# A new order of work on every engine, and a float32 neighbour product, in a two-layer graph kernel

## The diff under test

The calls of every engine are put in another order, by one list for the first pair, one for pairs 1 to 6, and one for the last. Besides the order:

- The supports of batches 0 to 3 stand ahead of the first pair's layer 1, with banks and weighted inputs of their own (`support_bank`, `weighted`); x of batches 2 and 3 is read from `x_early`. Adjacencies 2 and 3 are loaded sooner. Moments and bias of batches 0 and 1 are worked out one by one.
- The neighbour product takes `ms` and `e` as float32, in one matmul a tile; `am_hi`, `am_lo`, `msg_hi`, `msg_lo` and their operations go.
- The squares among the distance features are made by ScalarE (high part), with VectorE taking the low part; the factor -0.5 sits in the constants.
- The update of the last gate is scaled by 4 (`tail_gate`, `tail_o`), which takes one GpSimd operation out; the norm's epsilon is scaled as well. `tz` has two buffers.
- Channel vectors go from VectorE to GpSimd; filters and gate weights are split in pieces; two of six chunks of later x go from VectorE to ScalarE; the logarithm is taken of numerator and denominator apart.

```diff
+        def support_bank(n):
+            return bank_y if n == 1 else bank_p[1] if n == 2 else bank_s
+        def rows_of(n):
+            return x_early[n - 2] if n in (2, 3) else x_rows[n % 2]
+        def weighted(n):
+            return y_out[1] if n in (1, 3) else xt
...
             def tail_x(b):
                 pool.tensor_tensor(xd[b % 2][:], x1t[b // 2 % 2][:, b % 2, :], nn[:], ALU.subtract).then_inc(S["xd_done"], 1)
-                pool.wait_ge(S["xd_done"], b + 1)
-                pool.tensor_tensor(nn[:], x1t[b // 2 % 2][:, b % 2, :], nn[:], ALU.add).then_inc(S["xs_done"], 1)
...
+                act.activation(features(0)[:, :, :, 2], s, ACT.Square)
+                act.activation(features(1)[:, :, :, 1], s, ACT.Square).then_inc(S["shi_done"], 1)
...
-            def main_am_high(b, t):
-                act.activation(am_hi[:, b % 2, t, :], e[:, b % 2, t, :], ACT.Copy).then_inc(S["amhi_done"], 1)
...
-            def main_am_low(b, t):
-                dve.tensor_tensor(am_lo[:, i, t, :], e[:, i, t, :], am_hi[:, i, t, :].bitcast(F32), ALU.subtract
-                                  ).then_inc(S["amlo_done"], 1)
...
             def front_support(n):
                 pe.wait_ge(S[f"adj_in{n % 4}"], 16 * (n // 4 + 1))
                 pe.wait_ge(S["xt_done"], n + 1)
-                if n % 2:
-                    pe.wait_ge(S["y1_done"], T * n)
-                elif n > 2:
+                if n == 3:
+                    pe.wait_ge(S["y1_done"], T)
+                elif n % 2 == 0 and n > 2:
                     pe.wait_ge(S["nmlo_done"], n - 2)
-                elif n == 2:
+                elif n > 3:
                     pe.wait_ge(S["y1_done"], T * n)
...
             def nmp(b, t):
-                pe.wait_ge(S["amlo_done"], T * b + t + 1)
                 k = i * T + t
-                ins = passes((bank_s if i else bank_y)[:], msg_hi[:, k, :], msg_lo[:, k, 0:128], am_hi[:, i, t, :],
-                             am_lo[:, i, t, :], start=t == 0, stop=t == T - 1)
+                pe.wait_ge(S["am_done"], T * b + t + 1)
+                ins = pe.matmul((bank_s if i else bank_y)[:], ms[:, k, 0:128], e[:, i, t, :], start=t == 0, stop=t == T - 1)
...
             pe.wait_ge(S["zeros_done"], 1)
-            keep_clock(10)
+            keep_clock(2)
...
             front_support(0)
-            keep_clock(3)
+            keep_clock(2)
+            keep_clock(2)
             front_support(1)
-            pe.wait_ge(S["prep_ident"], 16)
-            keep_clock(10)
-            front_x1t(0, bank_d[0])
-            front_x1t(1, bank_d[1])
-            pe.wait_ge(S["pad_done"], 2)
+            front_support(2)
+            front_support(3)
+            front_x1t(0)
+            front_x1t(1)
```

TensorE's list of a middle pair, before and after, at its start:

```diff
                 main_conv1(a)
-                main_msg(a)
                 main_conv1(b)
+                main_msg(a)
                 main_msg(b)
-                if more:
-                    front_support(c)
+                front_support(c)
+                tail_rows(pa)
                 main_factors(a)
-                product(k, P10, 0)
-                if k > 0:
-                    tail_rows(pa)
+                main_factors(b)
+                product(k, P00, 0)
+                product(k, P00, 1)
+                product(k, P00, 2)
                 dist(a, 0)
...
```

More of the change, by code:

```diff
@@ L144, in build @@
         prep.close()
-        e, am_lo = over("e", "am_lo", [128, 2, T, N])
-        am_hi = sb("am_hi", [128, 2, T, N], F32R)
+        e = sb("e", [128, 2, T, N])
+        sb("steps_room", [128, 2, T, N])
         prep = ExitStack()
@@ L341, in step @@
                 pa, pb = a - 2, b - 2
-                more = k < PAIRS - 1
+                tail_x(pa)
                 sums(a)
-                if k > 0:
-                    tail_x(pb)
+                tail_x(pb)
                 sums(b)
-                if more:
[L348 to L356, removed]
+                front_pow_norm(c)
+                front_xt(d)
+                tail_pow(k)
+                front_pow_norm(d)
                 conv_x(k, 0)
                 conv_x(k, 1)
[L359 to L367, removed]
-                step(k)
+                if k < PAIRS - 2:
+                    front_xt(c + 2)
+                front_pow_rstd(k + 3)
+            for k in range(1, PAIRS - 1):
+                step(k)
+            tail_x(B - 4)
+            sums(B - 2)
+            tail_x(B - 3)
+            sums(B - 1)
+            tail_pow(7)
+            conv_x(PAIRS - 1, 0)
+            conv_x(PAIRS - 1, 1)
+            tail_x(B - 2)
             tail_x(B - 1)
@@ new lines, in _ @@
+            front_squares(3)
+            filter_high(4)
+            squares_ahead(2)
+            relu(0, h, "h_done")
+            features_high(0)
+            relu(0, h_hi, "hhi_done")
+            relu(1, h, "h_done")
+            relu(1, h_hi, "hhi_done")
+            tanh_table()
+            signals_high(0)
+            factor_a(0)
+            squares_ahead(3)
+            front_tanh(3)
+            signals_high(1)
+            main_exp(0, 0)
+            main_exp(0, 1)
+            squares_ahead(4)
@@ new lines, in _ @@
+            filter_high(5)
+            factor_a(1)
+            msg_relu(0)
+            squares_ahead(5)
+            gru_high(1)
+            main_exp(0, 2)
+            conv_shared(0)
+            msg_relu(1)
+            main_exp(0, 3)
+            main_exp(1, 0)
+            main_exp(1, 1)
+            main_exp(1, 2)
+            gru_high(2)
+            front_x1(2)
+            front_x1(3)
+            conv_high(0)
+            nmp_high(0)
+            main_exp(1, 3)
+            tanh_table()
@@ L545, in step @@
+            conv_high(1)
+            tail_h(0)
+            logs(2)
+            front_x1t(2)
+            tail_r(0)
+            nmp_high(1)
+            tail_h(1)
+            tail_n(0)
+            tail_z(0)
+            front_x1t(3)
             def step(k):
@@ L615, in step @@
                 nmp_high(b)
-                tail_n(a)
-                if more:
-                    front_x1t(d, bank_d[0])
-                tail_z(a)
-                if k == 0:
-                    logs(2)
-                    tanh_table()
-            for k in range(PAIRS):
-                step(k)
+                front_x1t(d)
+            for k in range(1, PAIRS - 1):
+                step(k)
+            tail_r(B - 3)
+            relu(B - 2, h, "h_done")
+            tail_n(B - 3)
+            relu(B - 1, h, "h_done")
@@ new lines, in _ @@
+            tail_z(B - 3)
+            relu(B - 2, h_hi, "hhi_done")
+            relu(B - 1, h_hi, "hhi_done")
+            features_high(PAIRS - 1)
+            msg_relu(B - 2)
+            factor_a(B - 2)
+            main_exp(B - 2, 0)
+            factor_a(B - 1)
+            msg_relu(B - 1)
+            signals_high(B - 2)
+            signals_high(B - 1)
+            main_exp(B - 2, 1)
+            main_exp(B - 2, 2)
+            main_exp(B - 2, 3)
+            tail_out(B - 4, 7)
+            tail_out(B - 3, 7)
@@ L626, in _ @@
+            main_exp(B - 1, 0)
+            conv_shared(PAIRS - 1)
+            main_exp(B - 1, 1)
+            main_exp(B - 1, 2)
+            nmp_high(B - 2)
+            main_exp(B - 1, 3)
+            conv_high(B - 2)
+            conv_high(B - 1)
+            tail_h(B - 2)
+            tail_r(B - 2)
+            tail_n(B - 2)
+            nmp_high(B - 1)
+            tail_z(B - 2)
+            tail_h(B - 1)
             tail_r(B - 1)
+            tail_n(B - 1)
             tail_z(B - 1)
-            tail_n(B - 1)
@@ new lines, in fill_pads, with fill_factors @@
+            def fill_pads():
+                for buf in (h_lo, h_hi):
+                    v = buf[:].bitcast(F32).rearrange("p a g b c -> p (a g b) c")
+                    dve.memset(v[:, :, 0:LEFT], 0.0)
+                    dve.memset(v[:, :, LEFT + 128:COLS], 0.0).then_inc(S["pad_done"], 1)
+            def fill_factors():
+                for i in range(2):
+                    dve.memset(da[i][:].bitcast(F32), 0.0).then_inc(S["rows_zero"], 1)
+                    dve.memset(db[i][:].bitcast(F32), 0.0).then_inc(S["rows_zero"], 1)
@@ new lines, in _ @@
+            main_features(0)
+            front_y1(2)
+            factor_b(0)
+            front_stats(2)
+            filter_low(1)
+            main_h_low(0)
+            main_h_low(1)
+            main_sums_low(0)
+            front_factor(3)
+            filter_low(2)
+            filter_low(3)
+            front_y1(3)
+            front_stats(3)
+            filter_low(4)
+            front_moments(3, 4)
+            main_sums_low(1)
+            factor_b(1)
+            main_am(0, 0)
+            main_am(0, 1)
@@ new lines, in _ @@
+            filter_low(5)
+            conv_u0(0)
+            series_of(2)
+            main_am(0, 2)
+            conv_u1(0)
+            main_am(0, 3)
+            main_am(1, 0)
+            front_bias(3)
+            main_am(1, 1)
```

(243 more changed lines are left out.)

720 lines of the change are left out of this document (366 added, 354 removed).

## The program it belongs to

```python
# layer 0
support = adj @ (artanh(|x|) * x / |x|)
x = layernorm(x + project(tanh(|support|) * support / |support|))
# layer 1 (xc is x transposed)
h = relu(bn1(conv1(xc)))                       # 1 tap
x_conv = relu(bn2(conv2(h)) + xc).T            # 17 taps
s = x @ w_se.T + b_se                          # 3 features
A = exp(-(|s_n|^2 + |s_m|^2 - 2 s_n.s_m)) * adj
msg = relu(x @ w_msg.T + b_msg)
x_nmp = A @ msg                                # the neighbour product
r, z, n = GRU gates of [x_conv, x_nmp] and x   # sigmoid, sigmoid, tanh
x = layernorm(x + (1 - z) * n + z * x)
```

## The kernel as it stood

| what | value |
|---|---|
| time, median of three | 501.59 us |
| time of the profiled execution, its span | 503.84 us, 501.9 us |
| TensorE (PE) busy | 436.4 us, 87% |
| VectorE (DVE) busy | 392.8 us, 78% |
| ScalarE (ACT) busy | 299.9 us, 60% |
| GpSimd (POOL) busy | 195.2 us, 39% |
| mean granted TensorE clock | 0.939 of full |
| `am_hi` by ScalarE, line 461, 64 times | 40.3 us |
| `am_lo` by VectorE, line 849, 64 times | 43.1 us |
| zeros by TensorE, line 1273, 23 products | 23.2 us |
| first and last eviction of the even batch's neighbour sum | at 99.0 and 473.7 us |

### One profiled run, no edit

One profiled execution on the slowest core, in us unless ns is written; L12 is line 12 of the kernel. 1 busy time (PEld: TensorE's weight loads), 2 busy tenths in 40 slices (PEclk: granted clock), 3 DMA queues, 4 the chain that ended last, 5 costly groups with the idle time before them and its releaser, 6 DMA issues.

```text
span 501.9 us, 7687 instructions
## 1 busy us (share of the span) xinstructions
PE 436.4 (87%) x2598; PEld 375.3 (75%) x2598; DVE 392.8 (78%) x954; ACT 299.9 (60%) x731; POOL 195.2 (39%) x148
## 2 busy tenths in 40 slices
PE   8597883987999899998999799979999899959960
PEld 3374883867997789777978798869978797759850
DVE  5743798768987888968896998698878889678753
ACT  6326845566847665665656674857477566647442
POOL 3305521925360734245532554162616423341232
PEclk9977997898999989998999999998999899979995
DMA  8650105020042005100222013200420010001001
GB/s 323 232 193 13 43 0 210 1 84 1 23 147 85 0 3 164 49 40 0 89 82 84 1 35 135 86 0 22 148 84 2 0 44 1 0 0 44 1 1 42
DMA packets 10118, 31.50 MB, mean 63 GB/s; under 512 B 1120, under 2 KB 1888, under 8 KB 7904
## 3 DMA queue, kind: packets, MB, share of 16 engines
q1 hardware_dynamic: 10080, 31.02, 18.0%
HBM read 26.82 MB, written 4.19 MB: 62 GB/s over the span
## 4 chain that ended last, share of the span: by engine, by line
PE 49%; DVE 29%; issue 7%; POOL 7%; ACT 6%; DMA 1%; POOLq 0%; SPq 0%; ACTq 0%; DVEq 0%
PE bank_p L1190 10%; PE bank_s L1107 6%; POOL xt L264 4%; PE bank_q L1190 4%; PE bank_d L1205 3%; PE bank_p L1092 2%; DVE xd L909 2%; DVE am_lo L849 2%; PE bank_q L1092 2%; PE bank_q L1268 2%; DVE y L746 2%; PE bank_p L1094 2%; PE bank_p L1093 2%; PE bank_q L1094 2%; PE bank_q L1093 2%
## 5 line engine op out<-in xcount | busy, mean ns | idle before, releaser
L1107 PE MATMUL bank_s<-xt,adj_sb 128*128 128x128 f32 x512 | 63.2, 284 | 6.0 <-DVE y L746 6.0
L1107 PEld LDWEIGHTS bank_s<-xt,adj_sb 128*128 128x128 f32 x512 | 61.7, 201 | 7.3 <-issue 7.3
L296 POOL TENSOR_TENSOR xd<-x1t,nn 128x512 f32<-128x512 f32 x16 | 23.0, 1437 | 104.7 <-ACT nn L509 104.7
L457 ACT ACTIVATE e<-bank_d 128x512 f32<-128x512 f32 x64 | 37.1, 596 | 29.5 <-PE bank_d L1205 29.4
L461 ACT ACTIVATE am_hi<-e 128x512 fp32r<-128x512 f32 x64 | 40.3, 629 | 16.5 <-DVE e L844 16.3
L264 POOL TENSOR_TENSOR xt<-x_rows,art 128x512 f32<-128x512 f32 x16 | 31.4, 1960 | 32.7 <-PE bank_s L1107 29.1
L844 DVE TENSOR_TENSOR e<-e,adj_sb 128x512 f32<-128x512 f32 x64 | 43.6, 681 | 0.0
L849 DVE TENSOR_TENSOR am_lo<-e,am_hi 128x512 fp32r<-128x512 f32 x64 | 43.1, 682 | 0.0
L270 POOL TENSOR_TENSOR norm<-ss,pow_half 128x4 f32<-128x4 f32 x16 | 20.0, 1248 | 56.4 <-ACT squares L405 56.4
L289 POOL TENSOR_TENSOR cv<-u,x1t 128x512 f32<-128x512 f32 x16 | 22.0, 1392 | 46.0 <-DVE u L861 46.0
L1190 PE MATMUL bank_q<-h_hi,conv_hi 128*128 128x260 f32 (+1 forms) x168 | 28.0, 292 | 5.0 <-issue 5.0
(11 more groups left out here) (259 smaller groups left out, 1293.6 us busy)
## 6 DMA issues: line engine op xcount, KB each, us to landing
adj_sb<-in_adj_t SPq DMA_DIRECT2D x16, 1024.0 KB, 5.7
x_rows<-in_x SPq DMA_DIRECT2D x16, 256.0 KB, 2.6
out<-y_out SPq DMA_DIRECT2D x16, 256.0 KB, 6.1
x_ahead<-in_x SPq DMA_DIRECT2D x6, 512.0 KB, 10.0
w_st<-in_w_conv SPq DMA_DIRECT2D x1, 1088.0 KB, 8.2
gru_st<-in_w_gru SPq DMA_DIRECT2D x1, 576.0 KB, 18.3
x_early<-in_x SPq DMA_DIRECT2D x2, 256.0 KB, 5.9
bms<-in_b_ms SPq DMA_DIRECT2D x1, 264.0 KB, 14.9
```

The lines of the kernel that those rows point to most:

```text
L296: pool.tensor_tensor(xd[b % 2][:], x1t[b // 2 % 2][:, b % 2, :], nn[:], ALU.subtract).then_inc(S["xd_done"], 1)
L457: act.activation(e[:, b % 2, t, :], bank_d[t % 2][:], ACT.Exp, scale=2.0).then_inc(S["exp_done"], 1)
L1107: last = pe.matmul(bank_s[:, tile(t)], adj_sb[n % 4][:, j, tile(t)], xt[:, j, :], start=j == 0, stop=j == T - 1)
```

## Forecast, written ahead of the run

TensorE was taken as the bound, with the float32 product adding 13 us on it. Net gains of 17 us at the start, 2.5 in the middle and 2 at the end took 501.6 to about 481 us, 80% range 468 to 496.

## On the chip

The edit saved 9.4% of the run time.

The kernel after takes 454.05 us (median of 4 runs, 452.97 to 455.28), the kernel before 501.62 us on the same chip: a ratio of 0.9059, 95% interval 0.9025 to 0.9093, so 47.6 us off. The profiled execution's span fell from 501.9 to 451.1 us, and the mean granted TensorE clock rose from 0.939 to 0.979.

A forecast was written before the change was run, and what follows sets the result against it.

The forecast's parts named there:

- The direction: Whole kernel: faster by over 0.5%, chance 0.87; within 0.5%, 0.05; slower, 0.08.
- the pace-setter: Middle of the kernel: TensorE sets the pace, busy 48.63 us in a stretch of 52 us.
- the float32 product: Every neighbour tile: 0.90 us instead of 0.70, adding 1.6 us a pair on TensorE, 13 us in all.
- the splits taken off VectorE and ScalarE: Weighted adjacency: 43.1 us leave VectorE and 40.3 us ScalarE, paying only through waits.
- the sum for the middle pairs: Six middle pairs: less idle time against the dearer product, gaining 0.4 us each, 2.5 us together.
- 2 of the 3.4 idle us per pair to go: Middle pairs: lighter engines, moved squares and earlier output rows remove 2 us of TensorE's 3.4 us idle per pair.
- The start: First pair: earlier begin, two supports of 3.6 us moved out and 5 us less waiting, 17 us in all.
- 5 us earlier: First pair's own work, begun at 46.37 us before: should begin some 5 us earlier with three banks and four supports in a row.
- The end: Kernel's end: the second GpSimd operation of 1.82 us leaves the chain, about 2 us gained.

## Review

### Why the prediction was right and wrong

The prediction said 481 us (468 to 496; its own terms add up to 480); 454.05 us were measured. The direction and the pace-setter were right: TensorE sets the pace, and the float32 product adds work on it, 1.3 us a pair by the trace where 1.6 us were forecast. It also held that the splits taken off VectorE and ScalarE count only through waits: with the float32 product alone, in the old order, the two engines had 79 us less work and the kernel took 501.17 us against 502.7.

**The main cause.** Half of the 47.6 us come from one small thing, the new update of the last gate: with that alone, in the old order, the kernel took 479.53 us against 503.47. Nearly all of it is the GpSimd addition that the update makes needless: taken away with z still in one buffer, it gave 479.99 us against 502.13. The addition had stretched two VectorE operations that ran beside it at six borders between pairs, from 0.68 to 1.80 us and from 0.18 to 1.29 us, and TensorE waited behind both. The other half lies in the first and the last pair: the update, the new squares and the float32 product together, in the old order, gave 478.64 us, and the kernel after with the old order put back in its six middle pairs 454.64 us. How this half splits between the order there and the smaller changes at the start (filters in pieces, channel vectors on GpSimd, the logarithms) was not tested.

**The step that failed** is the sum for the middle pairs, "2 of the 3.4 idle us per pair to go", less 1.6 us for the product, 0.4 us each and 2.5 us in all. Measured: 3.15 us each (53.45 to 50.30), 18.9 us in all. A pair is counted here from the transposes of its first batch's distance factors to those of the next pair. Three things were wrong in the sum.

- It put the GpSimd addition in the chain at the kernel's end alone, for about 2 us. The same addition stands in every pair's border, twice. For a pair's first batch, VectorE's update beside it took 1.80 us, z on ScalarE waited 2.08 us for that, and TensorE's convolution of the next pair's second batch waited 0.81 us for r behind z, a wait that the forecast had no term for. For the second batch, a copy among the distance features took 1.29 us beside it. The features came 4.8 us behind the messages, and 3.7 us with the addition gone; TensorE's wait for them fell from 2.24 to 1.15 us. The forecast took this wait as one for lighter engines and moved squares to cut. With the new squares alone the features still came 4.55 us behind the messages, and the kernel took 499.5 us against 502.7. With z in two buffers alone the wait for r went and the features stayed at 4.8 us: 491.46 us against 502.13.
- It left the clock out. Some middle pairs of the kernel before had a mean granted clock of 0.97, and such a pair took 54.15 us where one at 1.00 took 52.57. With the waits shortened, every middle pair has 1.00. This is 53.45 less 52.6, some 0.85 us a pair.
- It took the idle time of TensorE from the busy share. Idle fell by 2.6 us a pair, and the product added 1.3 us, yet the busy time of a pair at full clock rose only from 49.19 to 49.45 us. So about 1 us a pair went out of the busy time as well. Where it went stays open; a record's end is modelled and may cover short stalls, which no run here sets apart.

**The start** was forecast at 17 us and gave 23.4 up to pair 1. The first convolution starts at 42.8 us in place of 46.4, not 5 us earlier but 3.6. Most of the gain is inside the first pair. The update, the squares and the float32 product in the old order moved the start of pair 1 from 124.3 to 121.0 us, so they give 3.3 of the 23.4. With the supports of batches 2 and 3 and what follows from them put back into the first pair, the kernel took 464.85 us, some 10 us more than the kernel after; up to 7.2 us of that is a wait on VectorE's list that neither the kernel before nor the kernel after has. How the rest of the first pair's gain splits was not tested.

**The end** was forecast at 2 us and gave 8.5, and the forecast had no term for the last pair's own list. With the GpSimd addition alone gone, the last pair and what follows took 54.1 us where they took 56.9, and 1.1 of these 2.8 us lie in the wait for the features; so the 2 us were about right for what they counted. Waits of TensorE from the transposes of the last pair's factors on, in the kernel before (445 to 502 us):

```profile
PE bank_q L1268 <- DVE xd L915: 8.5, 2, 7.0
PE bank_d L1156 <- DVE uv L826: 5.8, 1, 5.8
```

in the kernel before with the update, the squares and the float32 product, in the old order (423 to 478 us):

```profile
PE bank_q L1236 <- DVE xd L894: 6.2, 2, 5.9
PE bank_d L1125 <- DVE uv L819: 4.4, 1, 4.4
```

and in the kernel after (403 to 451 us):

```profile
PE bank_q L1494 <- DVE xd L1061: 2.9, 1, 2.9
PE bank_d L1376 <- DVE uv L985: 1.0, 1, 1.0
PE bank_q L1413 <- DVE u L1007: 0.4, 1, 0.4
```

These stretches take 56.9, 55.0 and 48.4 us, at a mean granted clock of 0.83, 0.87 and 0.94; what the shorter waits give and what the clock gives was not set apart. This pair has no support to fill the wait for the features; the new list puts two products ahead of the factors in its place, and the end of the second batch's gates between the two output transposes, where the old list has nothing left to do.

### What to carry to other kernels

Where a wait recurs once per loop step, look past the tile that it names, both at what stands ahead of that tile in its engine's list and at what another engine does beside it: here an addition on an engine that is 39% busy stretched two VectorE operations, and no row of TensorE's waits named it. A run that leaves such a neighbour in place may hardly shorten the chain that it is meant to test. An operation removed from a loop is to be priced at every place where it stands, not only where it ends the kernel. When several changes come together, one run for each change in the old order tells soonest which of them carries the time: here three of them brought 1.5, 3 and 24 us.

### What the runs showed of the hardware

A VectorE operation with two SBUF inputs grew longer beside a GpSimd operation that reads two SBUF tensors. Of one line of the kernel before, and of the same line with GpSimd's second operation gone (min/median/max ns):

```profile
L909 DVE SCALAR_TENSOR_TENSOR xd<-tz,xd x16: 677/688/1796, 113.9 to 492.4; 128x512 f32<-128x512 f32 x16
```

```profile
L907 DVE SCALAR_TENSOR_TENSOR xd<-tz,xd x16: 676/679/692, 114.4 to 470.6; 128x512 f32<-128x512 f32 x16
```

The longest fell from 1796 to 692 ns; six of the 16 had taken about 1.79 us, each beside line 298. The Trainium skill ("GPSIMD Engine Reference", section "8. Key points") says that GpSimd shares its SBUF interfaces with VectorE and meets contention from VectorE instructions with two SBUF inputs; this agrees, and here it is VectorE's side that was stretched, 2.6 times. A copy with a single SBUF input grew as well beside that GpSimd operation, and is short without it (min/median/max ns):

```profile
L817 DVE CAST uv<-half x8: 786/1278/1297, 53.8 to 441.3; 128x24 fp32r<-128x24 f32 x8
```

```profile
L815 DVE CAST uv<-half x8: 175/176/1004, 54.2 to 423.8; 128x24 fp32r<-128x24 f32 x8
```

Taking away one GpSimd operation of some 1.5 us a batch, on an engine busy for 39% of the span, shortened the kernel by 22 us.
